# Two attention layers on one core: straight code in place of a loop over image pairs, and layer 1's score tile ahead of layer 0's

**Profile.** One profiled execution on the slowest core, in us unless ns is written; L12 is line 12 of the kernel. 1 busy time (PEld: TensorE's weight loads), 2 busy tenths in 40 slices (PEclk: granted clock), 3 DMA queues, 4 the chain that ended last, 5 costly groups with the idle time before them and its releaser, 6 DMA issues.

```text
span 1757.2 us, 47297 instructions
## 1 busy us (share of the span) xinstructions
PE 1565.0 (89%) x16777; PEld 1170.5 (67%) x16777; DVE 1345.7 (77%) x2547; ACT 1218.9 (69%) x1697; POOL 1252.4 (71%) x1039
## 2 busy tenths in 40 slices
PE   4889999898989989898998989989899898999965
PEld 2567777676767767676766767767676676776654
DVE  2578888787878878788787878878788787888853
ACT  2477777676767767677676767767677676777753
POOL 6997778677777878677676767868678676777600
PEclk9999999999999999999999999999999999999986
DMA  2699999999998999999899999999999999999964
GB/s 56 121 176 192 191 195 190 166 197 171 190 194 163 191 178 194 165 195 190 153 201 164 191 186 166 192 165 199 160 192 189 161 194 165 191 182 189 182 119 90
DMA packets 1081092, 305.20 MB, mean 174 GB/s; under 512 B 1067952, under 2 KB 1068624, under 8 KB 1080912
## 3 DMA queue, kind: packets, MB, share of 16 engines
q1 hardware_dynamic: 1079760, 302.41, 95.6%
q10 hardware_dynamic: 1152, 0.00, 0.0%
HBM read 17.13 MB, written 16.78 MB: 19 GB/s over the span
## 4 chain that ended last, share of the span: by engine, by line
PE 47%; ACT 22%; issue 14%; DVE 13%; POOL 2%; DVEq 1%; DMA 0%; ACTq 0%; SPq 0%; POOLq 0%
DVE nmax L499 9%; PE mixed L704 8%; PE mixed L706 7%; PE mixed L705 7%; ACT prob L404 7%; ACT scores L409 7%; PE scores L665 4%; PE scores L690 4%; PE bank_w L772 3%; PE bank_t L725 3%; PE scores L667 3%; PE scores L666 3%; ACT k_odd L438 2%; ACT v_head L456 2%; PE bank_w L762 2%
## 5 line engine op out<-in xcount | busy, mean ns | idle before, releaser
L704 PE MATMUL mixed<-v_head,pt 128*128 128x129 f16 x4096 | 746.1, 227 | 66.5 <-issue 63.8
L705 PE MATMUL mixed<-v_tail,pt 128*128 128x128 f16 x4096 | 745.1, 223 | 0.0
L706 PE MATMUL mixed<-v_head,pt 128*128 128x129 f16 x4096 | 745.1, 224 | 0.0
L499 DVE TENSOR_REDUCE nmax<-scores 128x1 f32<-128x1024 f32 x512 | 603.0, 1217 | 68.1 <-PE scores L690 46.9
L312 POOL TENSOR_TENSOR rows<-prob,rows 128x1024 f16<-128x1024 f32 x256 | 545.1, 2129 | 21.3
L409 ACT ACTIVATE scores<-scores,nmax 128x1024 f32<-128x1024 f32 x256 | 278.6, 1088 | 330.4 <-DVE nmax L499 330.4
L307 POOL TENSOR_SCALAR rows<-prob 128x1024 f16<-128x1024 f32 x256 | 267.9, 1046 | 310.7 <-ACT prob L404 308.9
L704 PEld LDWEIGHTS mixed<-v_head,pt 128*128 128x128 f16 x4096 | 408.5, 100 | 72.2 <-issue 67.7
L513 DVE SCALAR_TENSOR_TENSOR rows<-scores,rows 128x1024 f16<-128x1024 f32 x256 | 313.6, 1225 | 149.6 <-ACT rows L416 149.6
L705 PEld LDWEIGHTS mixed<-v_tail,pt 128*128 128x128 f16 x4096 | 415.5, 101 | 2.6 <-issue 0.3
L706 PEld LDWEIGHTS mixed<-v_head,pt 128*128 128x128 f16 x4096 | 407.1, 99 | 0.0
(11 more groups left out here) (93 smaller groups left out, 1927.2 us busy)
## 6 DMA issues: line engine op xcount, KB each, us to landing
x_raw<-in_x_dram SPq DMA_DIRECT2D x32, 512.0 KB, 4.9
out_dram<-y SPq DMA_DIRECT2D x64, 256.0 KB, 2.7
pt<-rows SPq DMA_TRANSPOSE x512, 4.6
w_qkv<-in_L_conv_qkv_w_dram SPq DMA_DIRECT2D x3, 64.0 KB, 3.8
w_proj<-in_L_conv_proj_w_dram SPq DMA_DIRECT2D x1, 64.0 KB, 3.7
w_v<-in_L_conv_Wv_dram SPq DMA_DIRECT2D x1, 64.0 KB, 3.6
b_qk<-in_L_conv_bk_dram SPq DMA_DIRECT2D x4, 0.1 KB, 2.4
b_qk<-in_L_conv_bq_dram SPq DMA_DIRECT2D x2, 0.1 KB, 3.1
```

Of the source, the lines that this page charges most:

```text
L499: nc.vector.reduce_max(nmax[layer][:, t:t + 1], scores[layer][:, :], AX.X, negate=True).then_inc(maxed[layer], 1)
L704: mm(mixed[l][:, 0:C + 1], head, vh[:, im.p, m, 0:C + 1], start=(m == 0), stop=False)
L705: mm(mixed[l][:, 0:C], head, vt[:, im.p, m, :], start=False, stop=False)
L706: done = mm(mixed[l][:, 0:C + 1], tail, vh[:, im.p, m, 0:C + 1], start=False, stop=(m == TILES - 1))
```

**Old kernel.**

| what | before |
|---|---|
| median of 3 runs | 1760.5 us |
| the profiled execution's own time | 1758.94 us |
| its span | 1757.2 us |
| tensor engine busy, matmul | 1565.0 us (89%) |
| VectorE busy | 1345.7 us (77%) |
| GpSimd busy | 1252.4 us (71%) |
| ScalarE busy | 1218.9 us (69%) |
| mean granted clock of the tensor engine | 0.964 |
| transposing and other data DMA, queue q1 | 302.41 MB, 95.6% of 16 engines |
| instruction transfers, queue q8 | 161, 2.64 MB |

**Task.**

```python
# layer 0: x is (32, 128, 32, 32)
h = group_norm(x, gn_w, gn_b).reshape(B, C, H * W)
q, k, v = split(einsum('oc,bcn->bon', qkv_w, h) + qkv_b[None, :, None], 3, axis=1)
attn = softmax(einsum('bcn,bcm->bnm', q, k) * C ** -0.5, axis=-1)
h = einsum('bcm,bnm->bcn', v, attn)
x = x + (einsum('oc,bcn->bon', proj_w, h) + proj_b[None, :, None]).reshape(B, C, H, W)
# layer 1
q = Wq x + bq;  k = Wk x + bk;  v = Wv x + bv        # over channels
attn = softmax(einsum('bdi,bdj->bij', q, k), axis=-1)
x = gamma[0] * einsum('bcj,bij->bci', v, attn) + x
```

**Change tried.**

`every_iteration` emits every iteration as straight code on all five engines, so that no engine has a loop, and the semaphore targets are constants throughout. On the tensor engine a slot's order was layer 0's left half (three matmuls), layer 1's tile (two), layer 0's right half (three); now it is layer 1's tile, then layer 0's two halves. Each tile's waits stand directly ahead of it, as before, and nothing else changes.

```diff
-LOOP = (2, 15)
...
-def every_iteration(engine, body):
-    for it in range(FIRST_IT + 1, 2 * LOOP[0]):
-        body(whole(it))
-    with engine.Fori(LOOP[0], LOOP[1]) as pair:
-        body(Image(pair, 0))
-        body(Image(pair, 1))
-    for it in range(2 * LOOP[1], LAST_IT + 1):
+def every_iteration(body):
+    for it in range(FIRST_IT + 1, LAST_IT + 1):
         body(whole(it))
...
-            def score0(im, t, h):
-                if h == 0:
-                    if t or im.at_least(1):
-                        pe.wait_ge(exped[0], im.n * TILES + t)
-                    if t in (0, 4):
-                        pe.wait_ge(qk_tailed, im.n * 4 + (3 if t == 0 else 4))
-                ns, cols = slice(t * C, (t + 1) * C), slice(h * HALF, (h + 1) * HALF)
-                done = split_product(scores[0][:, cols],
-                                     qk_head[:, im.p, Q_SIDE, ns], qk_tail[:, im.p, Q_SIDE, ns],
-                                     qk_head[:, im.p, K_SIDE, cols], qk_tail[:, im.p, K_SIDE, cols])
-                if h == 1:
-                    done.then_inc(scored[0], 1)
+            def score0(im, t):
+                if t or im.at_least(1):
+                    pe.wait_ge(exped[0], im.n * TILES + t)
+                if t in (0, 4):
+                    pe.wait_ge(qk_tailed, im.n * 4 + (3 if t == 0 else 4))
+                ns = slice(t * C, (t + 1) * C)
+                for h in range(2):
+                    cols = slice(h * HALF, (h + 1) * HALF)
+                    done = split_product(scores[0][:, cols],
+                                         qk_head[:, im.p, Q_SIDE, ns], qk_tail[:, im.p, Q_SIDE, ns],
+                                         qk_head[:, im.p, K_SIDE, cols], qk_tail[:, im.p, K_SIDE, cols])
+                done.then_inc(scored[0], 1)
...
-                    here = tile_at(it, k, SCORE[0])
-                    if here:
-                        score0(*here, 0)
                     if tile := tile_at(it, k, SCORE[1]):
                         score1(*tile)
-                    if here:
-                        score0(*here, 1)
+                    if tile := tile_at(it, k, SCORE[0]):
+                        score0(*tile)
```

More of the change, by code:

```diff
@@ L271, in _ @@
                 sp.dma_start(b1_qk[r:r + CQK, :], col(src)).then_inc(setup_loaded, 16)
-            every_iteration(sp, body)
+            every_iteration(body)
             for h in range(2):
@@ L393, in _ @@
             body(whole(FIRST_IT))
-            every_iteration(pool, body)
+            every_iteration(body)
         @block.scalar
@@ L492, in _ @@
             act.wait_ge(consts_made, 10)
-            every_iteration(act, body)
+            every_iteration(body)
         @block.vector
@@ L657, in _ @@
             setup()
-            every_iteration(dve, body)
+            every_iteration(body)
         @block.tensor
@@ L839, in _ @@
             setup()
-            every_iteration(pe, body)
+            every_iteration(body)
 _INS = ['x', 'L0_conv_gn_w', 'L0_conv_gn_b', 'L0_conv_qkv_w', 'L0_conv_qkv_b', 'L0_conv_proj_w',
```

**Outcome.** The edit saved 3.9% of the run time.

The changed kernel takes 1692.5 us (median; 1692.18 to 1692.77) against 1760.6 us of the kernel before in the same job: a ratio of 0.9614, 95% interval 0.9596 to 0.9632. It is 68 us faster where 111 us were forecast, and lies 7.5 us above the range. The profiled execution has a span of 1690.9 us and a mean granted clock of 0.987 (0.964 before); queue q8 carries 135 instruction transfers in place of 161, and a second instruction queue, q14, 70 in place of 19.

The account below looks back on a forecast made before the run. The tensor engine was taken to set the pace, busy 42.93 of 45 us, with the large loss at the loop's back edge. 1760.5 - 91 (back edges) - 20 (score order) = 1650 us, range 1615 to 1685 us.

Parts of the forecast that it names:

- the loop's back edge on the tensor engine: Between slots, the tensor engine stops twelve times on issue, 63.8 us in all; unrolling was to remove this, saving 91 us.
- The price of a stop: Cost of one back-edge pause: 7.55 us, 6.15 us of stopping and the rest mostly a low clock behind it; times 12.
- Every engine stops there together: At the loop's back edge all engines were said to stop at once, putting the cost of 91 us on the path.
- nobody catches up: After a back-edge stop no engine was expected to regain lost time, so all 12 x 7.55 us would count.
- the order's term: In attention slots, layer 1's score tile first was to fill part of the tensor engine's wait for the exponential, gaining 20 us.
- The way to slower: 161 instruction transfers of straight code each stop the tensor engine 0.7 us, returning 113 us, about 1763 us; slower: chance 0.03.

**Why the prediction was wrong.**

The kernel became 68 us faster because the stops at the back edge of the tensor engine's loop are gone, which is worth 76.9 us, and no faster than that because the new order of the score tiles costs 9.6 us.

**The main cause of the gain was named rightly: the loop's back edge on the tensor engine.** The kernel before stops twelve times between two slots, 63.8 us in all. With straight code and the old score order the kernel took 1682.9 us, 76.9 us less than the 1759.7 us of before. With straight code on the tensor engine alone and the loop kept on the other four it took 1681.9 us, so the whole gain comes from that one engine's loop.

The Trainium skill, page "Runtime: NRT & Kernel Launch", section "Instruction fetch mechanics", says that instructions are fetched ahead in sequence, and that a taken branch to a page outside the small window of the engine stalls until that page has been fetched. This trace agrees: every stop goes together with instruction transfers on queue q8. These are the rows of that queue (transfers, MB, share of 16 engines) in an early stop, 308.89 to 313.16 us, in a late one, 830.18 to 836.33 us, and in a whole image without a stop, 255.45 to 304.75 us:

```profile
q8 instruction: 1, 0.02, 1.4%
```

```profile
q8 instruction: 2, 0.03, 3.9%
```

```profile
q8 instruction: 4, 0.07, 0.5%
```

The five stops of 4.2 to 4.4 us hold one transfer each, and the seven of 5.9 to 6.15 us hold two. With the loop kept and the new score order all twelve stops hold two, and all last 5.9 to 6.1 us. With straight code 135 transfers pass without any such stop. That the engine waits for the transfers is the reading that fits all 24 stops; the profile itself calls the wait only issue.

**The price of a stop was too high.** The forecast took 7.55 us from one pair of images and multiplied by twelve, 91 us. The straight code gave 76.9 us, or 6.4 us a stop. The stops come in two sizes: the first five last 4.2 to 4.4 us, the other seven 5.9 to 6.15 us, and the pair read was one of the seven. An early stop in the timeline of the tensor engine before (the bracket holds the idle time), and the steps between h_head writes of an early and a late image with a stop, in ScalarE's timeline before:

```profile
313.16 0.28 PE L704 MATMUL mixed<-v_head,pt 128*128 128x129 f16 x1 [4.27 <-issue]
```

```profile
374.36 1.25 ACT L445 ACTIVATE h_head<-x_raw,gs 128x1024 f16<-128x1024 f32 x1
...
428.73 1.25 ACT L445 ACTIVATE h_head<-x_raw,gs 128x1024 f16<-128x1024 f32 x1
...
790.95 1.25 ACT L445 ACTIVATE h_head<-x_raw,gs 128x1024 f16<-128x1024 f32 x1
...
847.78 1.25 ACT L445 ACTIVATE h_head<-x_raw,gs 128x1024 f16<-128x1024 f32 x1
```

The images take 54.37 and 56.83 us. The image without a stop was also too short a measure: it is loop code and takes 49.31 us, where an image of straight code in the same order takes 49.43 us. The twelve images with a stop exceed 49.44 us, the usual step of straight code, by 77.6 us in sum, close to the 76.9 us that the run gave. The kernel before already had both paces, ahead of its first stop: two images of straight code take 49.45 us each, and the loop's first takes 49.31 us.

```profile
121.44 1.25 ACT L445 ACTIVATE h_head<-x_raw,gs 128x1024 f16<-128x1024 f32 x1
170.89 1.25 ACT L445 ACTIVATE h_head<-x_raw,gs 128x1024 f16<-128x1024 f32 x1
220.34 1.25 ACT L445 ACTIVATE h_head<-x_raw,gs 128x1024 f16<-128x1024 f32 x1
269.65 1.25 ACT L445 ACTIVATE h_head<-x_raw,gs 128x1024 f16<-128x1024 f32 x1
```

With straight code on the tensor engine alone an image takes 49.44 us too, so the 0.13 us belong to that engine's code and not to the others; why it is so stays open.

**"Every engine stops there together" was false; that nobody catches up held.** No other engine has an issue stop over 0.3 us. The waits around one stop in the kernel before, 829 to 842 us:

```profile
ACT qk L430 <- PE bank_t L667: 7.8, 1, 7.8
DVE rinv L509 <- PE mixed L706: 6.7, 2, 4.8
...
PE mixed L704 <- issue: 6.1, 1, 6.1
```

ScalarE and VectorE finish what they have, and then wait for the tensor engine. That gives nothing back: each of the twelve images with a stop is longer than 49.31 us by more than its stop, by 4.9 to 7.5 us.

**The sign of the order's term was wrong, and this is the larger of the two errors.** It makes some 30 us of the 42.5 us by which the time lies above the forecast, the price of the stops some 14 us. Either alone would have left the time within the range of 1615 to 1685 us: 1760.5 - 91 + 9.6 = 1679 us with the stops as forecast, 1760.5 - 76.9 - 20 = 1664 us with the order as forecast. Layer 1's tile first was to bring 20 us. It costs 9.6 us with straight code (1692.5 against 1682.9 us) and 13.7 us with the loop (1773.4 against 1759.7 us), where the stops became longer too. The forecast saw that layer 1's tile waits for VectorE's subtraction and that this ends near the exponential, but took "near" for harmless. One slot shows what it does. Before the change the exponential L404 ends at 890.91 us and the scores start at 890.96 us; layer 1's maximum L499 follows 1.29 us later, VectorE having waited for it (timelines of ScalarE, the tensor engine and VectorE, before):

```profile
889.80 1.11 ACT L404 ACTIVATE prob<-scores,ebias 128x1024 f32<-128x1024 f32 x1
...
890.96 0.39 PE L665 MATMUL scores<-qk_head 128*128 128x512 f16 x1 [0.50 <-ACT prob L404]
...
892.25 1.23 DVE L499 TENSOR_REDUCE nmax<-scores 128x1 f32<-128x1024 f32 x1 [0.95 <-PE scores L690]
```

The same slot of the kernel after (up to 912.86 us) and the start of the slot that follows it:

```profile
910.80 1.11 ACT L398 ACTIVATE prob<-scores,ebias 128x1024 f32<-128x1024 f32 x1
...
910.94 1.22 DVE L507 SCALAR_TENSOR_TENSOR rows<-scores,rows 128x1024 f16<-128x1024 f32 x1 [0.54 <-ACT rows L410]
...
912.22 0.60 PE L684 MATMUL scores<-qk 128*128 128x512 f16 x2 [0.81 <-DVE rows L507]
...
912.86 2.52 DVE L493 TENSOR_REDUCE nmax<-scores 128x1 f32<-128x1024 f32 x2 [0.56 <-PE scores L684]
...
917.73 0.59 PE L684 MATMUL scores<-qk 128*128 128x512 f16 x2
...
918.40 0.69 DVE L570 SCALAR_TENSOR_TENSOR v_tail<-bank_w,v_head 128x512 f16<-128x512 f32 x1 [0.68 <-ACT v_head L444]
...
919.01 1.22 DVE L493 TENSOR_REDUCE nmax<-scores 128x1 f32<-128x1024 f32 x1
```

The scores start 1.42 us after the exponential's start in place of 1.16 us, because they wait for the subtraction L507, which ends 0.25 us after the exponential. Everything behind them on the tensor engine starts that much later. The maximum does follow its scores 0.65 us sooner (0.64 in place of 1.29 us), as forecast. But in the next slot it comes 1.28 us after the scores' start, about as before (scores at 896.77 us, maximum at 898.07 us, 1.30 us later), since VectorE is held until it has made the low half of the values, L570, out of a projection of this very slot. In the image at hand VectorE waits for layer 1's scores once, and the tensor engine waits for the subtraction three times. The chain that ended last now reaches the scores of 912.22 us through the subtraction; in the kernel before no such subtraction is among the longest pieces of its chain from 780 to 960 us. The chain of the kernel after (start, us, what):

```profile
907.53 1.14 DVE nmax L493
908.70 1.10 ACT scores L403
909.88 1.03 ACT rows L410
910.94 1.24 DVE rows L507
```

Straight code in the old order waits 1.9 us an image for the exponential, and the changed kernel 1.9 us an image for the subtraction. So these sums do not show the loss; the runs do.

Two runs show that this wait is the cause. With the subtraction in two pieces, each released to its own matmul, the kernel with layer 1's tile first went from 1692.5 to 1672.6 us and its image from 49.80 to 49.28 us. The same edit with the old order and straight code gained 3.7 us, at the kernel's end, and left the image at 49.45 us. In the old order three matmuls of layer 0 cover the subtraction's last piece. That layer 0's tile in one piece does harm by itself was a rival; with the pieces in place the new order is the faster one, 1672.6 against 1679.2 us, tile in one piece and all.

**The way to slower did not come.** It had each instruction transfer of the straight code stop the tensor engine for 0.7 us. In the changed kernel that engine has one issue wait of 1.7 us in all, with 135 transfers on q8 (161 before). Those of q14 rose from 19 to 70, so that all instruction transfers together rose from 180 to 205, without any stop of the tensor engine to show for it.

**What to carry to other kernels.**

Price a loop's back edge on the engine that sets the pace, from several of its stops and against a stretch of straight code; straight code on that engine alone brought the whole gain here. When two producers free two tiles at nearly the same time, try which of the two may head the consumer's queue: here the one that ended 0.25 us later did harm there, until its producer released the result in pieces, and then that order was the faster one. An earlier start for a follower counted here only in the slots in which the follower was idle.

**What the runs showed of the hardware.**

Behind every one of the twelve stops the tensor engine's granted clock is low: 0.50 to 0.66 over the next 4 us, after 1.00 in the 6 us ahead of the stop. Around the first stop, which ends at 313.16 us, it is 0.50, the 1.2 GHz level, from 312 to 318 us and 0.98, the 2.4 GHz level but for a remainder, over the next 6 us. These are windows: the stretch, its length, the busy time of the tensor engine, its weight loads, VectorE, ScalarE and GpSimd, then the granted clock, the DMA share and GB/s:

```profile
312.00:318.00 6.00, 4.84 (x46) 4.84 (x47) 1.19 (x2) 0.77 (x1) 4.36 (x3) 0.50 1.14 191
318.00:324.00 6.00, 6.00 (x73) 4.72 (x72) 3.38 (x7) 3.64 (x6) 1.78 (x2) 0.98 0.63 125
```

A stop therefore costs more than its own length: an image with one takes 6.6 us more on the average than the loop's image without one, for 5.3 us of stopping (63.8 / 12). Among the five short stops the three with a clock of 0.50 behind them make images of 55.4 us, the two with 0.66 images of 54.2 and 54.4 us. The long stops hold two instruction transfers and the short ones one; why the loop's first five back edges need only one stays open. The 16 DMA engines, shown as 95.6% busy by the data queue before, did not hold the tensor engine up: their queue's share rose to 101.4% at 180 GB/s (174 before), and the tensor engine waited only 4.3 us for a turned tile.
